# A tenth 2 MB buffer laid over the first half's scratch tiles

### What is the reference?

```python
def _L0_conv_ref(x, w1, w2, g1, b1, g2, b2, lw1, lb1, lw2, lb2):
    xl1 = _bn_relu(_dwconv(x, w1), g1, b1)      # kernel H x 1
    xl2 = _bn_relu(_dwconv(x, w2), g2, b2)      # kernel 1 x W
    num = jnp.einsum('bck,bck->cb', xl1[:, :, 0, :], xl2[:, :, :, 0]).reshape(b, c)
    num = (num @ lw1.T + lb1) @ lw2.T + lb2
    num = jax.nn.softmax(num, axis=1)
    return x * num[:, :, None, None]
# _gn: group normalisation over 32 groups of 16 channels; _bn_relu: statistics over batch, height, width
x = x + _L0_conv_ref(_gn(x), w1, w2, g1, b1, g2, b2, lw1, lb1, lw2, lb2)
```

### Which lines change?

`xs` gets a tenth buffer, slot 9. To make room, `prod`, `tree`, `w2_copy`, `ident`, `sum_rows` and `affine_in`, which are used in the first half alone, are laid into slot 9; `w2_sb` moves into slot 3, so the load of `lw1` into that slot waits for the sums of the taps; `spread` shrinks from 8 to 2 blocks and its matmul uses 32 partitions; `z` loses its second half, for which `ps_y2` is used in place. The 28 repeated loads go round four buffers instead of three, the last seven in an order of their own; the second of them is issued ahead of the two stores of the kept units, and waits for the last row sums of the first half. Six half-units of image 1 are held instead of five.

```diff
--- before.py
+++ after.py
@@ -10,7 +10,7 @@
 JR = H // E
 JH = JR // 2
 UNITS = 2 * G
-S = 9
+S = 10
 HALF = JH * W
 QG = 4
 Q = G // QG
@@ -33,7 +33,7 @@
 FQ = Q // 2
 RING3 = 19
 KEPT = 4
-HELD = 5
+HELD = 6
 REWORK = FIRST - KEPT
 REWORK_AT = list(range(FIRST + 1, UNITS - 6)) + [UNITS - 5, UNITS - 3]
 ACT_SCALES = G - 3
@@ -58,15 +58,17 @@
         return u % 4 + 4 * b
     if b == 0:
         return (4, 5, 0, 1)[u % 4]
-    return {UNITS - 5: 2, UNITS - 2: 4, UNITS - 1: 5}.get(u, 6 + u % 2)
+    return {UNITS - 6: 9, UNITS - 5: 2, UNITS - 2: 4, UNITS - 1: 5}.get(u, 6 + u % 2)
 
 
 def rework_slot(r):
-    return (8, 2, 3)[r % 3]
+    if r < REWORK - 7:
+        return (8, 9, 2, 3)[r % 4]
+    return (9, 2, 3, 8, 3, 8, 3)[r - REWORK + 7]
 
 
 def last_slot(i):
-    return (2, 6, 7, 4, 5, 3, 8, 0, 1)[i % S]
+    return (9, 2, 6, 7, 4, 5, 8, 3, 0, 1)[i % S]
 
 
 LOADS = [[] for _ in range(S)]
@@ -119,27 +121,39 @@
         xs = sb("xs", [P, S, HALF])
         lw1_sb = xs[:, 3].rearrange("p (t o k) -> p t o k", t=CT, o=HT)
         lw2_sb = xs[:, 7].rearrange("p (o c) -> p o c", o=HT)
+        w2_sb = xs[:, 3, 0:G * JR].rearrange("p (g j) -> p g j", g=G)
+
+        taken = [0]
+
+        def early(*shape):
+            n = 1
+            for d in shape:
+                n *= d
+            part = xs[:, S - 1, taken[0]:taken[0] + n]
+            taken[0] += n
+            return part
+
+        prod = early(B, POOL_ROWS, W).rearrange("p (b r w) -> p b r w", b=B, r=POOL_ROWS)
+        tree = early(2, B, POOL_ROWS, LEFT).rearrange("p (t b r w) -> p t b r w", t=2, b=B, r=POOL_ROWS)
+        w2_copy = early(2, W).rearrange("p (t w) -> p t w", t=2)
+        ident = early(P)
+        sum_rows = early(2, QG, CG).rearrange("p (d a c) -> p d a c", d=2, a=QG)
+        affine_in = early(4, G).rearrange("p (i g) -> p i g", i=4)
 
         taps = sb("taps", [P, 2, JR, 2 * CG])
         w1_sb = sb("w1_sb", [P, G, JR])
         w2_c = sb("w2_c", [P, CT, W])
-        w2_copy = sb("w2_copy", [P, 2, W])
-        spread = sb("spread", [P, GB, P])
-        prod = sb("prod", [P, B, POOL_ROWS, W])
-        tree = sb("tree", [P, 2, B, POOL_ROWS, LEFT])
+        spread = sb("spread", [P, 2, P])
         mul_junk = sb("mul_junk", [P, 2, SET, W], mybir.dt.float8e5)
         sq_junk = sb("sq_junk", [P, HALF], mybir.dt.float8e5)
         mixed = sb("mixed", [P, CT, C])
-        z = sb("z", [P, 2, B * W])
-        w2_sb = z[:].rearrange("p i n -> p (i n)").rearrange("p (g j) -> p g j", g=G)
-        prob = z[0:1, 0, :]
+        z = sb("z", [P, B * W])
+        prob = z[0:1, :]
 
         own = sb("own", [P, CG])
         own2 = sb("own2", [P, 2, 2 * CG])
         fold4 = sb("fold4", [P, 32])
         sel = sb("sel", [P, 2, E, 2 * CG])
-        ident = sb("ident", [P, P])
-        sum_rows = sb("sum_rows", [P, 2, QG, CG])
         row_mask = sb("row_mask", [P, 2])
         share = sb("share", [P, 1])
         one = sb("one", [1, 1])
@@ -149,7 +163,6 @@
         block_mask = sb("block_mask", [P, GB])
 
         y2s = sb("y2s", [P, 2 * QG, B, JR])
-        affine_in = sb("affine_in", [P, 4, G])
         affine = sb("affine", [P, 2, 2, Q])
         lb1_sb = sb("lb1_sb", [P, HT])
         bias = sb("bias", [1, C])
@@ -276,6 +289,8 @@
             def load_again(r):
                 s = rework_slot(r)
                 n = LOADS[s].index(("re", r))
+                if s == S - 1 and n == 0:
+                    sp.wait_ge(y2_done, FIRST)
                 if n:
                     before = LOADS[s][n - 1]
                     if before[0] == "x":
@@ -296,6 +311,7 @@
             sp.dma_start(bias[:], lb2).then_inc(small_loaded, 16)
             load(2, 0)
             load(2, 1)
+            sp.wait_ge(taps_summed, 1)
             sp.dma_start(lw1_sb.rearrange("p (t b) o k -> p t b (o k)", b=B),
                          lw1.rearrange("(t p b) o -> p t b o", p=P, b=B)).then_inc(lw1_loaded, 16)
             sp.dma_start(lw2_sb, lw2.rearrange("(o p) c -> p o c", p=P)).then_inc(lw2_loaded, 16)
@@ -306,12 +322,12 @@
             load_again(0)
             for u, b in SEQUENCE[2 * FIRST:2 * FIRST + 4]:
                 load(u, b)
+            load_again(1)
             for i in range(0, KEPT, 2):
                 u = FIRST - KEPT + i
                 sp.wait_ge(scaled_kept[0], i // 2 + 1)
                 sp.dma_start(out_v[u // 2, :, 0, part_of(u)], xs[:, slot_of(u, 0), :]
                              ).then_inc(x_stored[slot_of(u, 0)], 16)
-            load_again(1)
             for g in range(FG + 1, G):
                 for b in range(B):
                     for hf in range(2):
@@ -343,8 +359,9 @@
                                                pattern=pattern, channel_multiplier=mult)
 
             then_wait(nc.gpsimd.memset(spread[:], 0.0))
-            then_wait(select(spread[:].rearrange("p g (c e) -> p g c e", e=E),
-                             [[-CG, GB], [-1, CG], [0, E]], 0, 1, ALU.not_equal, 1.0))
+            for r in range(4):
+                then_wait(select(spread[:].rearrange("p v (c e) -> p v c e", e=E),
+                                 [[-CG, 2], [-1, CG], [0, E]], -32 * r, 1, ALU.not_equal, 1.0))
             pool.sem_inc(masks_built, 1)
             then_wait(nc.gpsimd.memset(own[:], 1.0))
             then_wait(select(own[:], [[-E, CG]], 0, 1, ALU.is_ge, 0.0))
@@ -486,7 +503,8 @@
                     pe.wait_ge(rows_done, SETS * 4 * (g - 1))
                     if g - 2 < FG:
                         pe.wait_ge(w2_copied, g - 1)
-                nc.tensor.matmul(ps_w2[g % 2][:, 0:W], spread[:, g % GB, :], w2_c[:, g // GB, :],
+                rows = slice(32 * (g % GB // 2), 32 * (g % GB // 2) + 32)
+                nc.tensor.matmul(ps_w2[g % 2][:, 0:W], spread[rows, g % 2, :], w2_c[rows, g // GB, :],
                                  start=True, stop=True).then_inc(w2_ready, 1)
 
             def convolve(u):
@@ -762,15 +780,15 @@
                     act.wait_ge(dots_ready, 2 * q)
                 if q == FQ:
                     act.wait_ge(prob_turned, 1)
-                for i, y in enumerate((ps_y1, ps_y2)):
+                for i, (to, y) in enumerate(((z, ps_y1), (ps_y2, ps_y2))):
                     for b in range(B):
-                        nc.scalar.activation(z[:, i, b * W:(b + 1) * W], y[:, b * W:(b + 1) * W], ACT.Identity,
+                        nc.scalar.activation(to[:, b * W:(b + 1) * W], y[:, b * W:(b + 1) * W], ACT.Identity,
                                              scale=r[:, b:b + 1], bias=off[:, i, b:b + 1]).then_inc(z_done, 1)
 
             def rectify(q):
                 act.wait_ge(affine_ready, q + 1)
-                for i, to in enumerate((z[:, 0], ps_y2[:])):
-                    nc.scalar.activation(to, z[:, i], ACT.Relu, scale=bn_a[:, i:i + 1],
+                for i, y in enumerate((z, ps_y2)):
+                    nc.scalar.activation(y[:], y[:], ACT.Relu, scale=bn_a[:, i:i + 1],
                                          bias=bn_b[:, i:i + 1]).then_inc(relu_done, 1)
 
             def exponential(row):
@@ -874,7 +892,7 @@
                                           ).then_inc(filter_copied, 1)
                 if h == 6:
                     dve.wait_ge(masks_built, 3)
-                    nc.vector.tensor_reduce(same[:], spread[:].rearrange("p l m -> p m l"), AX.X, ALU.add)
+                    nc.vector.tensor_reduce(same[:], spread[:].rearrange("p v m -> p m v"), AX.X, ALU.add)
                     nc.vector.tensor_reduce(row_mask[:], sum_rows[:].rearrange("p d a c -> p d (a c)"), AX.X, ALU.add)
                     nc.vector.tensor_reduce(
                         affine[:].rearrange("p i k q -> p (i k q)"),
@@ -931,7 +949,7 @@
                     dve.wait_ge(affine_ready, q)
                 for i in range(2):
                     dve.wait_ge(z_done, 4 * q + 2 * (i + 1))
-                    last = nc.vector.bn_stats(bn_st[:, i], z[:, i])
+                    last = nc.vector.bn_stats(bn_st[:, i], (z, ps_y2)[i][:])
                 then_wait(last)
                 for i in range(2):
                     last = nc.vector.bn_aggr(bn_mv[:, i], bn_st[:, i])
@@ -941,7 +959,7 @@
                 dve.wait_ge(relu_done, 2 * (q + 1))
                 for b in range(B):
                     nc.vector.scalar_tensor_tensor(
-                        out=z[:, 1, b * W:(b + 1) * W], in0=z[:, 0, b * W:(b + 1) * W], scalar=1.0,
+                        out=z[:, b * W:(b + 1) * W], in0=z[:, b * W:(b + 1) * W], scalar=1.0,
                         in1=ps_y2[:, b * W:(b + 1) * W], op0=ALU.mult, op1=ALU.mult,
                         accum_out=dots[:, q, b:b + 1]).then_inc(dots_ready, 1)
 
```

### Where does the old version spend its time?

The page is one execution under the profiler, slowest core; times in us unless marked ns, Lnnn a source line. Parts: engine busy times, 40 slices in busy tenths (PEclk is TensorE's granted clock), DMA queues, the critical chain, the costliest instruction groups (busy, mean ns, idle before and its releaser), DMA issues.

```text
span 1729.3 us, 14874 instructions
## 1 busy us (share of the span) xinstructions
PE 550.7 (32%) x4326; PEld 227.6 (13%) x4326; DVE 929.8 (54%) x4104; ACT 664.4 (38%) x507; POOL 336.8 (19%) x472
## 2 busy tenths in 40 slices
PE   3588766653233433443344244430000000000000
PEld 1133212122111211111112121110000000000000
DVE  5899999956455665555566556752222222222220
ACT  4688887864454455444554456600000000000000
POOL 7678887820000000000000000000000000000000
PEclk9899888875566555565566666755555555555555
DMA  9999999979999999999999979999999999999999
GB/s 393 425 427 427 406 404 426 426 321 420 430 431 428 431 430 430 430 430 430 430 429 430 430 311 428 431 380 430 431 431 431 431 431 432 431 432 431 431 431 410
DMA packets 52290, 726.12 MB, mean 420 GB/s; under 512 B 6257, under 2 KB 6769, under 8 KB 8050
## 3 DMA queue, kind: packets, MB, share of 16 engines
q1 hardware_dynamic: 34066, 460.94, 62.8%
q10 hardware_dynamic: 18144, 264.25, 35.9%
HBM read 456.73 MB, written 268.44 MB: 419 GB/s over the span
## 4 chain that ended last, share of the span: by engine, by line
DMA 54%; another core or an unknown queue 26%; DVE 8%; ACT 4%; PE 4%; issue 1%; SPq 1%; POOL 0%; ACTq 0%; POOLq 0%; DVEq 0%
DMA xs<-in_x 48%; DVE mul_junk L902 6%; DMA out<-xs 5%; ACT sq_junk L715 2%; PE ps_part L503 1%; DVE xs L976 1%; DMA z<-in_w 1%; ACT xs L782 1%; SPq L328 1%; PE ps_part L633 1%; ACT z L767 0%; PE ps_y L531 0%; PE ps_l L595 0%; PE ps_part L518 0%
## 5 line engine op out<-in xcount | busy, mean ns | idle before, releaser
L902 DVE SCALAR_TENSOR_TENSOR mul_junk<-xs,ps_w 128x256 fp8e5<-128x256 f32 x1856 | 643.2, 417 | 297.4 <-DMA xs<-in_x 294.4
L715 ACT ACTIVATE sq_junk<-xs 128x4096 fp8e5<-128x4096 f32 x128 | 463.2, 3619 | 283.5 <-DMA xs<-in_x 275.7
L976 DVE TENSOR_SCALAR xs<-xs,scale,shift 128x4096 f32<-128x4096 f32 x95 | 227.2, 2411 | 399.9 <-DMA xs<-in_x 399.3
L518 PE MATMUL ps_part<-xs,taps 128*32 128x256 f32 x2048 | 218.2, 601 | 425.1 <-DMA xs<-in_x 425.1
L503 PE MATMUL ps_part<-xs,taps 128*32 128x512 f32 x1024 | 154.1, 751 | 109.9 <-DMA xs<-in_x 105.3
L782 ACT ACTIVATE xs<-xs,shift,scale 128x4096 f32<-128x4096 f32 x33 | 125.4, 3800 | 118.5 <-DMA xs<-in_x 113.0
L518 PEld LDWEIGHTS ps_part<-xs,taps 128*32 128x32 f32 x2048 | 92.2, 161 | 531.8 <-issue 357.1
L417 POOL TENSOR_TENSOR rstd_b<-var,minus_half 128x1 f32<-128x1 f32 (+1 forms) x36 | 20.4, 568 | 714.2 <-DVE var L926 714.2
L902 DVE DVE_READ_ACCUMULATOR mul_junk<-xs,ps_w 128x1 f32 x1856 | 153.7, 83 | 0.0
L388 POOL TENSOR_TENSOR prod<-xs,w_copy 128x768 f32<-128x768 f32 x64 | 116.5, 1825 | 59.8 <-DMA xs<-in_x 57.0
L503 PEld LDWEIGHTS ps_part<-xs,taps 128*32 128x32 f32 x1024 | 43.7, 133 | 211.3 <-issue 211.3
(11 more groups left out here) (107 smaller groups left out, 349.7 us busy)
## 6 DMA issues: line engine op xcount, KB each, us to landing
xs<-in_x SPq DMA_DIRECT2D x215, 2048.0 KB, 27.6
out<-xs ACTq DMA_DIRECT2D x126, 2048.0 KB, 32.6
xs<-in_lw SPq DMA_DIRECT2D x2, 2048.0 KB, 20.9
out<-xs SPq DMA_DIRECT2D x2, 2048.0 KB, 10.7
w_c<-in_w_rows SPq DMA_DIRECT2D x1, 512.0 KB, 3.8
w_sb<-in_w SPq DMA_DIRECT2D x1, 512.0 KB, 9.0
z<-in_w SPq DMA_DIRECT2D x1, 512.0 KB, 23.1
affine_in<-in_g SPq DMA_DIRECT2D x2, 16.0 KB
```

The lines of the kernel that those rows point to most:

```text
L518: last = nc.tensor.matmul(ps_part[b][32 * a:32 * a + 32, 0:W], taps[:, g % 2, hf * JH + j, :], xs[:, s, j * W:(j + 1) * W], start=(hf == 0 ...
L715: nc.scalar.activation(sq_junk[:], xs[:, s, :], ACT.Square, accum_out=sq_sum[:, u % 2, u // 2, b:b + 1], saturate=False).then_inc(squared, 1)
L902: last = nc.vector.scalar_tensor_tensor(out=mul_junk[:, sets[0] % 2, j - first, :], in0=xs[:, s, j * W:(j + 1) * W], scalar=1.0, saturate= ...
L976: return nc.vector.tensor_scalar(xs[:, s, :], xs[:, s, :], scale[:, b, g:g + 1], shift[:, b, g:g + 1], ALU.mult, ALU.add)
```

### How long did it take before?

| What | Before |
|---|---|
| median of 3 runs | 1732.04 us (1730.69 to 1732.15) |
| the profiled execution's own time, and its span | 1731.81 us, 1729.3 us |
| busy share of the span: PE, DVE, ACT, POOL | 32%, 54%, 38%, 19% |
| bytes moved, mean rate | 726.12 MB, 420 GB/s |
| HBM read, written | 456.73 MB, 268.44 MB |
| chain that ended last: loads of `xs`, stores of `out` | 48%, 5% |
| loads of `xs` issued by SyncE | 215, median 27.6 us to landing |
| stores issued by ScalarE | 126, median 32.6 us to landing |
| end of the last softmax's chain: first scaling of row 1 | 1143.70 us |
| a store issued by ScalarE at 1007.16 us: until it landed | 21.37 us |

### What was expected?

Transfers were taken to bound the kernel nearly everywhere, at 430 GB/s over 16 full DMA engines. Gains of 4.9 + 4.9 + 8 = 17.8 us were to bring 1732 to 1714 us, range 1707 to 1724 us.

### What happened to the run time?

Run time stayed within half a per cent, down by 0.45%.

| What | Before | After |
|---|---|---|
| median | 1731.66 us (6 runs, 1730.69 to 1732.15) | 1723.49 us (6 runs, 1722.93 to 1727.3) |
| ratio after / before, 95% interval | | 0.9955 (0.9944 to 0.9967) |
| profiled execution, its span | 1731.81 us, 1729.3 us | 1723.45 us, 1721.1 us |

A forecast was written before the change was run, and what follows sets the result against it.

The forecast's parts named there:

- sixth load ahead at row 0's softmax: At row 0's softmax, one more load, needing only the first half's row sums, fills 4.9 us of the dry stretch.
- sixth held half-unit: In the last pass, holding six half-units instead of five takes out one load, worth 4.9 us.
- stretch of low rates at 1015 to 1030 us: Around 1015 to 1030 us, new buffer order removes a wait for reload 25's store, winning 8 of 10.8 us.
- row 1's gap would stay: At row 1's softmax, four loads ahead remain, so the gap there should stay; no gain or loss counted.
- The waits of the last reloads in two buffers: Rival: reloads 25, 26, 27 each drain the queues, 32 us in place of 10.8, giving 1743 us; chance of slower 0.03.

### Why was the prediction wrong?

Direction and range held (faster; 1723.5 us, 0.5 us inside the edge of 1707 to 1724), the size did not: 8.2 us measured, 17.8 us forecast (4.9 us for a sixth load ahead at row 0's softmax, 4.9 us for a sixth held half-unit, 8 us for a stretch of low rates at 1015 to 1030 us).

**The step that failed: the stretch at 1015 to 1030 us.** The prediction read the rates of 241, 46 and 72 GB/s as 10.8 us of lost transfer and counted 8 us of them as won. It was worth nothing that the runs can show: with one repeated load put back into its old buffer the stretch returned (238, 46 and 26 GB/s) and the kernel took 1724.7 us, against 1723.5 us without it. This is the main cause of the outcome. A load counts as landed when the last of its sixteen shares lands, and the last share fell steadily behind the others, to 24 us by 980 us, in both kernels (the lag). SyncE did wait for a buffer there, but for a store of which 15 shares had landed by 1024.2 us and the last landed at 1028.5 us. The low rates were the other engines standing while the slowest one, itself not idle, caught up. The mean of 430 GB/s hid this: 16 KB in 0.611 us are 26.8 GB/s for one engine, and sixteen times that, 429 GB/s, is reached only while all sixteen have work.

**That row 1's gap would stay** failed for the same reason. Since the lag is no longer worked off at 1015 us (the last share of unit 61's load for image 0 lands 22.4 us behind the first, before it was 1.8 us), the others stand at row 1's softmax instead: the bytes missing from 1120 to 1150 us went from 3.7 to 8.8 us. The chain of waits shows what came of it (PE is TensorE). Before, then after, from the last but one load to the first scalings of row 1:

```profile
1090.56 20.59 DMA xs<-in_x
...
1123.17 1.75 PE ps_y L531 x2
1124.92 0.52 PE ps_m L569 x2
1125.44 0.85 PE ps_m L572 x4
...
1143.70 16.36 DVE xs L976 x7
1160.08 48.35 DMA out<-xs
```

```profile
1087.26 22.00 DMA xs<-in_x
...
1121.27 1.04 PE ps_y L549 x2
1122.32 0.31 PE ps_m L587 x2
1122.63 0.45 PE ps_m L590 x4
...
1140.20 16.36 DVE xs L994 x7
1156.59 48.94 DMA out<-xs
```

That load landed 1.9 us earlier and the softmax ended 3.5 us earlier, where the sixth load (4.9 us) and this stretch (8 us) together should have brought 12.9 us. Of the 1.6 us between the two, 1.3 us are luck that nobody forecast: the statistics' last matmuls ran at a granted clock of 0.99 (2.4 GHz) and took 1.8 us, where before they ran at 0.53 (1.2 GHz for most of it) and took 3.1 us; ahead of them TensorE had mostly waited in both, busy for 0.6 of 4.3 us after and for 1.1 of 3.7 us before.

**Six held half-units, 4.9 us:** right. From the end of row 1's softmax to the end of the span it is 585.6 us before (1729.3 - 1143.7) and 580.9 us after, 4.7 us less. Five held and one more load ahead took 1726.5 us, 3.0 us more: the gap had room for a part of that load only.

**The sixth load, 4.9 us:** about half of it came. From 483 to 986 us all loads but one landed 2.4 to 2.5 us earlier than before. The missing bytes at row 0's softmax were worth 9.8 us, but no engine moved anything for 3.6 us of it alone. In the profiles of variants with the sixth load whose softmax of row 0 ended about as before, the last share of a late repeated load (reload 24) came 3.2 to 4.1 us earlier. In the profile of after, that softmax ended at 371.95 us instead of 369.33 us, because TensorE stood still for 2.97 us (the hole) in the middle of its turn of the row sums. With the sixth load put behind the stores again the kernel took 1728.9 us, 5.4 us more than after the change; but that profile has the hole with five loads ahead, and no engine moved anything for 6.2 us.

```profile
357.00 0.74 PE L561 MATMUL ps_y<-y2s,sel 128*32 128x64 f32 x17 [2.97 <-issue]
```

The waits of the last reloads in two buffers, the rival of the prediction, did appear (reload 25 was issued at 977 us, not 950 us, and the rate fell to 249 GB/s from 975 to 980 us). They cost little, not 32 us: the lead over the kernel before fell there from 2.5 to 1.7 us, and it stayed at 4.1 us in the kernel with reload 25 back in its old buffer.

**What slows the engine.** Taking away 1024 TensorE matmuls took seven 16 KB instruction packets off their queue and gained nothing (1726.1 us). Taking away 512 of VectorE's row products, with as many reads of their sums, took seven of the 8 KB instruction packets off theirs, and the kernel took 1716.5 us, 7.0 us less. In the trace of before one such packet takes 0.31 us, and the longest of the 16 KB packets that begin within 0.03 us of its end takes 1.19 us on average instead of 0.61: 0.89 us together, 6.2 us for seven, near to the 7.0 us. The lag fits it better still: from the first load behind row 0's softmax to reload 24 at 980 us it grew by 22.4 to 23.6 us in all six traces with sixteen such packets in between, and by 13.0 us in the one with ten, 1.3 to 1.5 us per packet. The 0.89 us of a packet and its neighbour explain some 14 of the 24 us; what makes up the rest of a packet's share is open. That run also shortened VectorE's own work, so the packets are the likely cause and not shown alone; that of reload 24's shares the lag of the slowest fell, and not that of the second slowest (13.7 us), speaks for them.

### What carries over to other kernels?

Before a stretch of low transfer rate is counted as time to win, look at the DMA share: near 1/16 it is one engine working, and here closing the stretch only moved it. Look for the spread between a load's first and last share, and ask first how long no engine moves anything: at row 0's softmax that time (3.6 us), and not the missing bytes (9.8 us), was near what the sixth load gained in profiles without TensorE's hole (3.2 to 4.1 us). It is no sharp rule, as at row 1's softmax 2.8 us of an extra load were hidden without such time. Where transfers bound a kernel, a byte saved is worth its time, and so may be an instruction saved, on an engine that itself has time to spare.

### What did the runs show of the hardware?

- Instruction packets cost transfer time: 0.99 us each on the queue of 16 KB packets, 0.31 us on that of 8 KB, and the packet behind is stretched. The Trainium skill, "Runtime: NRT & Kernel Launch", section "Instruction fetch mechanics", says that instructions come in blocks of 16 KiB for 256 of them, and that crossing a block costs one DMA tail-bump, mostly hidden. TensorE's 8652 matmuls and weight loads make 33.8 such blocks, and the page of the profile has 34 packets on that queue, which agrees. The other queue differs: leaving out 1024 of VectorE's instructions took its packets of 8 KB from 46 to 38 over the span, 128 instructions each. And if these packets are the cause, they were not hidden here, where transfers bound the kernel: leaving out seven of them between 400 and 1115 us went with 7.0 us.
- TensorE's hole goes with a late packet: in the kernel after, the packet of 16 KB that was moved at 348 us before was moved at 354 us, and TensorE went on at 357.00 us. The hole of 2.97 us came in two of the seven traces, once with the sixth load ahead and once without it, and in these two the packet began at 354 and 355 us, in the other five at 348 to 349 us. That TensorE waited for it is the likely reading; why it came late is open.
